# A graph network's first sweep: five tiles of column 0 brought forward, and the orders around them moved

### What is the reference?

```python
h = relu(layernorm(x)); d = rsqrt(adj.sum(axis=1) + 1e-6)
out = (adj * d[:, None] * d[None, :]) @ (h @ W0 + b0)           # layer 0
x = x + relu(batchnorm(out) * gamma + beta)
h = relu(layernorm(x)); h = swish((adj @ h) @ W1 + b1)           # layer 1
x = x + swish((adj @ h) @ W1 + b1)
h = relu(layernorm(x)) @ W2 + B2                                 # layer 2
mask = (adj < 0.5) & ~eye; r = where(mask, adj, 1)
x = x + where(mask, exp(-(1/r - 1/mu)**2 / (2*sigma**2)), 0) @ h
h = relu(layernorm(x)) @ W3; a = adj + eye; d3 = rsqrt(a.sum(1)) # layer 3
x = x + (d3[:, None] * a * d3[None, :]) @ h + b3
```

### What does the change do?

In the order of the loads, the tiles (2,0), (3,0), (4,0), (5,0) and (7,0) come directly behind row 0 and ahead of row 1. VectorE sums each of them alone into `partial` (`row_part`, two shorter adds) and adds that into its row's sum later (one 512-wide add); these five rows have seven other tiles. Their layer-0 products are made alone in a PSUM bank, copied to SBUF by ScalarE (`spill`) and added at the row's evacuation. Each row's product (i, i-1) moves behind the fold of row i, but (2,1) stays ahead of fold 2. The inputs' `norm`, `scale`, `transpose` and `support` stand at other places of the row; the bias on `support0` is added by VectorE (`input_bias`) and no longer by GpSimd. Tile (0,2) is used in the first sweep, too. The first sweep has 12 tile buffers for loads (three of them in `weights`) where it had 10.

```diff
@@ -47,10 +47,14 @@
 TINY = 1e-18
 CUTOFF = 0.5
 LAST_ROW_AFTER = (L0, 0, 4)
-HALVED_VISITS = (NP - 1, 2 * NP - 1, 3 * NP - 1)
-X_PAIR_BEHIND_VISIT = {NP - 1: 1, 2 * NP - 1: 2, 4 * NP - 1: 3}
-FIRST_ROW = ("norm 0 norm 1", "scale 0 transpose 0", "scale 1 support 0", "transpose 1 support 1", "", "", "", "")
-INPUT_ORDERS = {0: ("norm",), 4: ("scale", "transpose"), 5: ("support",)}
+PARTED = (2, 3, 4, 5, 7)
+HALVED_TILES = ((0, 0), (1, 1), (2, 2))
+X_PAIR_BEHIND = {(0, 0): 1, (2, 4): 2, (4, 3): 3}
+FIRST_ROW = ("norm 0 norm 1", "scale 0 transpose 0", "scale 1 support 0", "transpose 1 support 1", "", "", "bias 0 bias 1", "")
+COLUMN_ORDERS = {2: "product 0 0 norm 2", 3: "product 2 0", 4: "scale 2 product 3 0", 5: "product 4 0 transpose 2",
+                 7: ""}
+SECOND_ROW = ("", "product 5 0 support 2", "", "product 7 0", "", "", "", "")
+INPUT_ORDERS = {1: ("norm",), 3: ("scale",), 5: ("transpose",), 6: ("support",)}
 LN_SLOTS = 8
 LAST_BUT_ONE = (NP - 1, NP - 2)
 
@@ -83,12 +87,12 @@
 
 def early_layer0(i, j):
 
-    return j == i + 1 and i < 3
+    return j == i + 1 and i < 3 or (i, j) == (0, 2)
 
 
 
 STAGES = {
-    IN: [(0, "norm"), (0, "scale"), (0, "transpose"), (0, "support")],
+    IN: [(0, "norm"), (0, "scale"), (0, "transpose"), (0, "support"), (0, "bias")],
     "batch_norm": [(0, "bn_apply"), (2, "untranspose"), (2, "norm"), (3, "scale")],
     L1A: [(2, "dense")],
     L1B: [(1, "dense"), (2, "norm"), (4, "transpose"), (6, "support")],
@@ -106,6 +110,9 @@
     fresh_last = lambda i, rest: [*range(i - 1), *rest, *range(max(i - 1, 0), i)]
     rows = [(i, j, False, j <= i or early_layer0(i, j)) for i in up
             for j in ([0] if i == 1 else []) + fresh_last(i, range(NP - 1, i, -1))[:7 if i != 1 else 6] + [i]]
+    parted = [t for t in rows if t[0] in PARTED and t[1] == 0]
+    rows = [t for t in rows if t not in parted]
+    rows[NP:NP] = parted
     l0 = [(i, j, True, False) for i in up for j in range(i + 1, NP) if not early_layer0(i, j)]
 
     l1a = [(i, j, True, False) for j in up for i in (0, 1)] + [(1, 0, False, True)]
...
@@ -239,7 +246,9 @@
             self.readers["ht"][panel.ht] = s.e
             made_by = ("small", s.e)
             if layer == IN:
-                self.made["support", i] = s.e
+                panel.e = s.e
+        elif what == "bias":
+            self.emit("input_bias", i=i, e=panel.e)
         if (layer, what) in MAKES:
             of, time = MAKES[layer, what]
             self.made_by[of, i] = made_by
@@ -261,40 +270,53 @@
                 what, i = words.pop(0), int(words.pop(0))
                 if what == "product":
                     j = int(words.pop(0))
-                    self.product(visit_of[i, j], L0, i, j, "chain")
+                    self.product(visit_of[i, j], L0, i, j, "spill" if i in PARTED and j == 0 else "chain")
                 else:
                     assert inputs[i].stages[0][1] == what, (what, i)
                     self.stage(inputs[i])
 
+        for i, j, _, _ in rows:
+            visit_of[i, j] = len(self.visits)
+            self.visits.append(Step("visit", i=i, j=j))
+
         for i in range(NP):
+            row = [j for r, j, _, _ in rows if r == i and not (i in PARTED and j == 0)]
             if i == 0:
                 orders = FIRST_ROW
+            elif i == 1:
+                orders = SECOND_ROW
             else:
-                todo = [f"product {i} 0", f"product {i - 1} {i - 1}"][::1 if i > 1 else -1]
-                todo += [f"product {i - 2} {i - 1}"] if i >= 2 and early_layer0(i - 2, i - 1) else []
-                todo += [f"product {i} {j}" for j in range(1, i)]
+                todo = [f"product {i - 1} {i - 2}"] if i != 3 else []
+                todo += [f"product {r} {i - 1}" for r in range(i - 1, -1, -1) if r == i - 1 or early_layer0(r, i - 1)]
+                todo += [f"product {i} {j}" for j in range(0 if i not in PARTED else 1, i - 1 if i != 2 else i)]
                 orders, given = [], 0
-                for n in range(NP):
-                    upto = -(-(n + 1) * len(todo) // NP) if n < NP - 1 else len(todo)
-                    upto = upto if n >= NP - 2 else min(upto, len(todo) - 1)
+                for n in range(len(row)):
+                    upto = -(-(n + 1) * len(todo) // len(row)) if n < len(row) - 1 else len(todo)
+                    upto = upto if n >= len(row) - 2 else min(upto, len(todo) - 1)
                     inputs_now = [f"{what} {i + 1}" for what in INPUT_ORDERS.get(n, ()) if i + 1 < NP]
+                    inputs_now += [f"bias {i}"] if n == 2 else []
                     orders.append(" ".join(todo[given:upto] + inputs_now))
                     given = upto
-            for n, (_, j, _, _) in enumerate(rows[NP * i:NP * i + NP]):
-                v = len(self.visits)
-                self.visits.append(Step("visit", i=i, j=j))
-                visit_of[i, j] = v
-                s = self.emit("row_add", visit=v, i=i, n=n, last=n == NP - 1)
+            for n, j in enumerate(row):
+                s = self.emit("row_add", visit=visit_of[i, j], i=i, n=n, last=n == len(row) - 1)
                 s.before = self.row_visit if n else None
-                self.row_visit = v
+                s.next_is_last = n == len(row) - 2
+                self.row_visit = visit_of[i, j]
                 self.row_adds += n > 0
                 s.adds = self.row_adds
-                if n == NP - 1:
+                if s.last:
                     self.emit("fold", i=i)
                     self.emit("degrees", i=i)
                     self.made_by[L0, i] = ("scaled", i)
                 run(orders[n])
+                if i == NP - 1 and s.last:
+                    run(f"product {i} {i - 1}")
+            if i == 0:
+                for n, r in enumerate(PARTED):
+                    self.emit("row_part", visit=visit_of[r, 0], i=r, n=n)
+                    run(COLUMN_ORDERS[r])
         self.last_row = visit_of[NP - 1, NP - 1]
+        self.first_visits = len(self.visits)
 
     def run_due(self):
 
@@ -323,12 +345,15 @@
         key = (kind, layer, i)
         if key not in self.groups:
             taken = [g.bank for g in self.groups.values()]
-            free = [(kind, b) for b in range(MAIN_BANKS if kind == "main" else CHAIN_BANKS)]
+            if kind == "spill":
+                free = [("main", 0), ("main", MAIN_BANKS - 1)]
+            else:
+                free = [(kind, b) for b in range(MAIN_BANKS if kind == "main" else CHAIN_BANKS)]
             if kind == "chain" and layer == L0:
 
                 free += [("main", MAIN_BANKS - 1)]
             free = [b for b in free if b not in taken]
-            bank = min(free, key=lambda b: (b[0] != kind, self.bank_user.get(b, (kind, 0))[1]))
+            bank = min(free, key=lambda b: (b[0] != kind, self.bank_used.get(b, 0)))
             self.groups[key] = Step("group", bank=bank, products=0, bank_free=self.bank_user.get(bank, (kind, 0)))
         g = self.groups[key]
         g.products += 1
@@ -346,7 +371,10 @@
         n = self.count[kind]
         self.count[kind] += 1
         self.bank_user[g.bank] = (kind, n + 1)
-        if kind == "chain" and layer == L0 and held_to_the_end(i):
+        self.bank_used[g.bank] = k + 1
+        if kind == "spill":
+            self.emit("spill", i=i, bank=g.bank, k=k)
+        elif kind == "chain" and layer == L0 and held_to_the_end(i):
             s = self.emit("layer0_evacuate", i=i, bank=g.bank, k=k, chain_count=n + 1)
             s.held = True
         elif kind == "chain":
...
@@ -481,8 +511,11 @@
     def run(self):
         all_sweeps = sweeps()
         for main, chain, tiles in all_sweeps:
-            for i, _, m, ch in tiles:
+            for i, j, m, ch in tiles:
                 held = main == L0 and held_to_the_end(i)
+                if chain == L0 and i in PARTED and j == 0:
+                    self.size["spill", L0, i] = 1
+                    continue
                 for key, on in ((("main", main, i), m and not held), (("chain", chain, i), ch), (("chain", L0, i), held)):
                     self.size[key] = self.size.get(key, 0) + on
         for n, (main, chain, tiles) in enumerate(all_sweeps):
...
@@ -588,6 +621,9 @@
         def psum(name):
             return ctx.enter_context(nc.psum_tensor(name, [P, PANEL], fp32))
 
+        flat = [b[:, n, :, :].rearrange("p b n -> p (b n)") for b in (silu, scratch) for n in range(2)]
+        spilled = dict(zip(PARTED, [sums_t[:, 0, :], sums_t[:, 1, :]] + flat))
+
         banks = {("main", b): psum(f"main_{b}") for b in range(MAIN_BANKS)}
         banks.update({("chain", b): psum(f"chain_{b}") for b in range(CHAIN_BANKS)})
         small = [psum(f"small_{b}") for b in range(SMALL_BANKS)]
...
@@ -746,15 +792,8 @@
             nc.gpsimd.affine_select(out=ident[:, :], in_=ident[:, :], compare_op=ALU.not_equal, fill=1.0, base=0,
                                     pattern=[[-1, P]], channel_multiplier=1).then_inc(consts_made, 1)
```

(83 more changed lines are left out.)

### What does the profiler show before the change?

The page is one execution under the profiler, slowest core; times in us unless marked ns, Lnnn a source line. Parts: engine busy times, 40 slices in busy tenths (PEclk is TensorE's granted clock), DMA queues, the critical chain, the costliest instruction groups (busy, mean ns, idle before and its releaser), DMA issues.

```text
span 1231.5 us, 8782 instructions
## 1 busy us (share of the span) xinstructions
PE 1174.3 (95%) x3077; PEld 548.5 (45%) x3077; DVE 746.7 (61%) x808; ACT 624.9 (51%) x478; POOL 128.4 (10%) x85
## 2 busy tenths in 40 slices
PE   1689999998999999999999999999999999999998
PEld 1344444444444444444445444444444444444444
DVE  6999980115766666667655777787466767731113
ACT  2122210003968888778757677988338486710000
POOL 4433410011500000000001000000111000000000
PEclk9899999998999999999999999999999999999999
DMA  9999988975697797578798444455765765658871
GB/s 360 419 420 421 421 329 296 371 273 184 214 398 297 284 362 287 188 278 328 281 391 346 166 174 167 171 206 191 289 251 217 266 230 204 227 206 308 301 276 35
DMA packets 52433, 339.74 MB, mean 276 GB/s; under 512 B 5766, under 2 KB 10791, under 8 KB 12071
## 3 DMA queue, kind: packets, MB, share of 16 engines
q1 hardware_dynamic: 42480, 304.11, 65.3%
q10 hardware_dynamic: 9910, 35.08, 7.1%
HBM read 306.64 MB, written 32.52 MB: 275 GB/s over the span
## 4 chain that ended last, share of the span: by engine, by line
PE 85%; DVE 5%; ACT 4%; DMA 3%; issue 2%; POOL 1%; SPq 0%; DVEq 0%; ACTq 0%
PE main L1247 52%; PE chain L1247 29%; DMA tiles<-in_adj_dram 3%; PE small L1262 2%; DVE weights L1180 1%; POOL d L785 1%; DVE recips L1182 1%; ACT recips L922 1%; DVE weights L1187 1%; PE small L1289 1%; ACT recips L923 1%; PE main L1297 1%; ACT operand_a L873 0%; PE small L1281 0%; DVE recips L1022 0%
## 5 line engine op out<-in xcount | busy, mean ns | idle before, releaser
L1247 PE MATMUL main<-tiles,operand_b 128*128 128x512 f32 x792 | 349.6, 595 | 0.1
L1247 PE MATMUL chain<-tiles,operand_b 128*128 128x512 f32 x688 | 310.7, 597 | 4.8 <-ACT operand_b L847 4.8
L1247 PEld LDWEIGHTS main<-tiles,operand_b 128*128 128x128 f32 x792 | 149.2, 191 | 178.6 <-issue 178.0
L1247 PE MATMUL main<-tiles,operand_a 128*128 128x512 f32 x512 | 227.2, 596 | 0.5 <-ACT operand_a L866 0.5
L1247 PEld LDWEIGHTS chain<-tiles,operand_b 128*128 128x128 f32 x688 | 130.2, 191 | 164.4 <-issue 163.0
L1180 DVE TENSOR_TENSOR weights<-tiles,recips 128x2048 f32<-128x2048 f32 x64 | 147.0, 2297 | 91.0 <-ACT recips L923 74.3
L1187 DVE SCALAR_TENSOR_TENSOR weights<-tiles,recips 128x2048 f32<-128x2048 f32 x64 | 148.0, 2313 | 73.8 <-ACT recips L932 73.8
L931 ACT ACTIVATE recips<-recips,radial 128x2048 f32<-128x2048 f32 x64 | 128.0, 2000 | 81.3 <-DVE recips L1182 75.8
L1247 PEld LDWEIGHTS main<-tiles,operand_a 128*128 128x128 f32 x512 | 97.0, 191 | 118.2 <-issue 118.2
L1182 DVE SCALAR_TENSOR_TENSOR recips<-weights,recips 128x2048 f32<-128x2048 f32 x64 | 146.7, 2292 | 2.2
L922 ACT ACTIVATE recips<-tiles,tiny 128x2048 f32<-128x2048 f32 x64 | 127.5, 1993 | 34.5 <-DVE weights L1187 33.7
(11 more groups left out here) (117 smaller groups left out, 570.6 us busy)
## 6 DMA issues: line engine op xcount, KB each, us to landing
tiles<-in_adj_dram SPq DMA_DIRECT2D x247, 1024.0 KB, 6.7
kept_weights<-weights ACTq DMA_DIRECT2D x29, 1024.0 KB, 7.4
weights<-kept_weights SPq DMA_DIRECT2D x29, 1024.0 KB, 4.9
weights<-in_adj_dram SPq DMA_DIRECT2D x9, 1024.0 KB, 10.1
tiles<-in_adj_dram SPq DMA_DIRECT2D x6, 512.0 KB, 21.4
x<-in_x_dram SPq DMA_DIRECT2D x4, 512.0 KB, 16.7
weights<-degrees ACTq DMA_DIRECT2D x1, 2048.0 KB, 10.6
out_dram<-scratch ACTq DMA_DIRECT2D x7, 256.0 KB, 4.0
```

Source lines behind the costliest of these rows:

```text
L1247: last = nc.tensor.matmul(bank[:, :], operand_of[s.layer][:, B * s.j + b, :], moving[:, b, :], start=s.first and b == 0, stop=s.last and b ...
```

### How long did it take before?

| | |
|---|---|
| median of 3 runs | 1235.43 us (1232.84 to 1237.3) |
| profiled execution, its own time | 1233.28 us |
| its span in the trace | 1231.5 us |
| TensorE (PE) busy | 1174.3 us, 95% |
| VectorE (DVE) busy | 746.7 us, 61% |
| ScalarE (ACT) busy | 624.9 us, 51% |
| GpSimd (POOL) busy | 128.4 us, 10% |
| HBM read, written | 306.64 MB, 32.52 MB |
| chain that ended last | PE 85%, DVE 5%, ACT 4%, DMA 3%, issue 2%, POOL 1% |

### What was expected?

The prediction took TensorE, busy 95% of the span, as the limit, with VectorE pacing early folds. Removing 8.8 us and adding 8.1 to 10.1 us gave about -0.7 to +1.3 us: 1236 us, range 1230 to 1241.

### What happened to the run time?

Change in run time: -0.39%.

The changed kernel takes 1231.01 us (median of 14 runs, 1229.02 to 1232.16), the kernel before in the same comparison 1235.36 us (14 runs, 1232.7 to 1237.53). The ratio is 0.9961, with a 95% interval of 0.9951 to 0.9970: faster by 0.39% (the two medians alone give 0.9965). A second comparison gave 0.9974 (0.9965 to 0.9983). The profiled execution took 1230.79 us (span 1229.1 us).

What follows compares the result with a forecast made beforehand.

Steps and rivals of the forecast that it cites:

- Fold 1 comes 12.5 us later, near 66.8 us: Between folds 0 and 1, five added loads of 2.5 us each were to delay fold 1 from 54.29 to near 66.8 us.
- TensorE waits about 2 us at fold 1, at full clock: Ahead of fold 1, five early products (17.5 us) were to leave about 2 us of wait and no low clock.
- VectorE's adds then pace the folds, with 20.2 us a row: Behind fold 1, VectorE was to set the pace: some 20.2 us a parted row, against 21.2 before.
- Some 2 us of wait at fold 2: Fold 2 was expected at 87 us, some 2 us after TensorE is ready.
- An operand comes 4.1 us behind its fold: Product (2,2), now directly behind fold 2, was to wait 4.1 us for its operand, the latency seen before.
- Perhaps 2 us of low clock behind fold 2: Behind the added waits, a low TensorE clock was to cost perhaps 2 us.
- Six waits of 0.6 to 2.3 us up to 110 us: TensorE's remaining idle time up to 110 us before the change; only 1.7 us of a late scale's wait counted as removed.
- later rows limited by TensorE in both kernels: Later rows were to have TensorE as limit with the same work, carrying the early difference of -0.7 to +1.3 us to the end.
- the sum: Removed 8.8 us against added waits and low clock of 8.1 to 10.1 us: about -0.7 to +1.3 us.
- The strongest other way, 1230 us: Quicker VectorE and operand scaling, no clock drop, most of 8.8 us won: 1230 us; no own chance, faster overall 0.25.
- the 8.8 us at fold 1 and the late scale: Expected removal: 4.2 us wait and 2.9 us low clock around fold 1, plus 1.7 us of a late scale's wait.
- my terms at folds 1 and 2: Added waits of 2, 2 and 4.1 us at folds 1 and 2, perhaps 2 us low clock: 8.1 to 10.1 us.

### Why was the prediction wrong?

The forecast was 1236 us, no change, with 1230 to 1241 as its range and a gain of over 0.3% given one chance in four; the time was 1231.0 against 1235.4 us, a gain of 0.39% (0.30 to 0.49), and 0.26% (0.17 to 0.35) in a second comparison. The time lies inside the range, but the direction was missed.

**The main cause.** The changed kernel gains on the first 180 us, between the fold of row 0 (TensorE's sum over the partitions, from which row 0's factor `d` is made) and the transposition of `d` at the end of this part. There TensorE idles 11.3 us instead of 14.4. What went away are not the waits for folds, which the early products seem made to fill: those grew from 4.2 to 7.7 us. It is the many short waits between folds, for operands and for input panels, which fell from 10.0 to 3.6 us. (A *product* is one tile of `adj` times a panel of the operand; the *panels* are the input's, normalised, scaled, transposed and multiplied by the weights. "Others" below are all of TensorE's waits in the stretch but those for folds.)

| kernel | ratio to before | 95% interval | fold 0 to transposition of `d` | waits for folds | others |
|---|---|---|---|---|---|
| before | 1 | | 178.85 us | 4.2 us | 10.0 us |
| norm behind the first add, bias on VectorE, alone | 0.9989 | 0.9977 to 1.0001 | 175.60 us | 4.3 us | 8.1 us |
| the change without these two | 0.9982 | 0.9971 to 0.9994 | 176.97 us | 8.4 us | 3.4 us |
| the change without the early column and the early (0,2) | 1.0009 | 0.9997 to 1.0020 | 178.17 us | 10.3 us | 5.1 us |
| the same with (1,0) ahead of fold 1 | 1.0027 | 1.0013 to 1.0041 | 181.23 us | 10.5 us | 4.0 us |
| the whole change | 0.9961 and 0.9974 | 0.9951 to 0.9970, 0.9965 to 0.9983 | 176.50 and 175.56 us | 7.7 and 7.2 us | 3.6 and 2.7 us |

The table shows what does what. Norm and bias, moved alone, end the short waits for operands behind the folds (four of 0.3 to 0.6 us). The rest of the change, without them, ends those for input panels (4.6 us), as a product or a fold now stands between a panel's transposition and its support, and leaves 1.4 us of waits for operands behind folds. But the same order without the early column makes TensorE wait 10.3 to 10.5 us for folds, and nothing is won: in the rows of eight the product (i,0) did not need the newest operand and filled TensorE behind each fold; when (i, i-1) takes that place and nothing else is brought forward, TensorE runs dry ahead of folds that had no wait (2.55 or 4.91 us at fold 3; 1234.4 and 1237.7 us in all). The early column brings these waits back to 7.2 to 8.4 us, and takes 1 us off the first operand's wait (2.0 us with it, 3.0 without).

How much each half is worth is less certain. By the ratio, norm and bias alone bring 0.11% (its interval holds 1) and the rest of the change 0.18%; together 0.29%, between the whole change's 0.26% and 0.39%. On the stretch they don't add up: 3.25 and 1.88 us against 2.35 and 3.29 us for the whole, so there norm and bias alone do as much as the whole change. No run tries the early (0,2) or the two added tile buffers alone; both kernels without the early column have these buffers and gain nothing.

Point by point:

- *Fold 1 comes 12.5 us later, near 66.8 us.* Right: 67.00.
- *TensorE waits about 2 us at fold 1, at full clock; 4.2 us of wait and 2.9 us of low clock go away.* Wrong, and in the direction of too much gain: it waited 5.79 us, the fold took 1.86 and the product behind it 5.22 us. TensorE was there at 61.2 us, sooner than at the 64.8 us of the forecast (66.8 less 2), since it began sooner (first product at 36.98, 38.25 before) and the product that had stood behind each panel's transpose and support now stood between them.
- *VectorE's adds then pace the folds, with 20.2 us a row.* Its role was right, its size wrong: 18.8 us. I left out that the last add ahead of a fold ran against GpSimd: ahead of folds 2 and 3 it took 1.64 us before and 0.69 after, with the bias gone from GpSimd.
- *Some 2 us of wait at fold 2.* Right: 1.87.
- *An operand comes 4.1 us behind its fold, a new wait of 4.1 us.* Wrong: 2.6 us (fold 2 ends at 87.61, the product starts at 90.21), and a support stands in that time, so 1.60 us of wait. I took the old latency over, although the change moves what makes it long: `d` fell from 2.8 to 1.2 us on average.
- *Perhaps 2 us of low clock behind fold 2.* It came: 6.42 us for the product, 2.7 above its usual 3.67.
- *Six waits of 0.6 to 2.3 us up to 110 us, and later rows limited by TensorE in both kernels.* This is the step that failed. The trace has five such waits (0.78, 2.31, 0.78, 0.78 and 0.59 us). I named them as "the rest", took 1.7 us of the largest into the sum, put the others at nothing without a reason and took the later rows to have none. In fact all of them went, with those behind the later folds: 2.3 us for the scale, three of 0.78 us for `rows_t`, the transposed panel (2.3 us), four of 0.3 to 0.6 us for an operand (2.0 us), and 1.4 of the first operand's 3.4 us: 8.0 us where the sum had 1.7.
- *The strongest other way, 1230 us: VectorE and the operand's scaling are quicker, no clock drop comes, and most of the 8.8 us at fold 1 and the late scale stays won.* Near in number, and right on the quicker row and operand; but the low clock came at both folds, and the waits for folds grew. So the nearness is in part luck.

So my terms at folds 1 and 2 made too good a picture (up to 10.1 us of waits and low clock expected, 5.79 + 1.87 + 1.60 of wait and about 2.5 + 2.75 of low clock measured, 14.5 us), and the gain comes from terms that the sum left out. With the 7.1 us that stood at fold 1 before and the 8.0 us of short waits, these rows give 0.6 us less; the stretch is 2.35 us shorter, and the other 1.7 us are not traced to a row (the first product is 0.3 us shorter, and each wait costs a little more than its idle time, as told below).

**What `d` waited for.** Between a fold and its operand GpSimd raises four elements per partition to a power, which gives `d`. VectorE and GpSimd before, around fold 2 (timelines):

```profile
77.49 2.29 DVE L1019 TENSOR_TENSOR recips<-weights,tiles 128x2048 f32<-128x2048 f32 x1
79.89 11.88 DVE L1022 TENSOR_TENSOR recips<-recips,tiles 128x2048 f32<-128x2048 f32 x5
```

```profile
78.00 2.65 POOL L785 TENSOR_TENSOR d<-deg_in,minus_half 128x4 f32<-128x4 f32 x1 [2.57 <-ACT row_sum L843]
```

and after:

```profile
86.42 2.28 DVE L1062 TENSOR_TENSOR recips<-tiles 128x2048 f32<-128x2048 f32 x1
88.62 0.86 DVE L1021 BATCH_NORM_STATS2 ln_stats<-x 128x6 f32<-128x128 f32 x4
```

```profile
87.96 1.61 POOL L824 TENSOR_TENSOR d<-deg_in,minus_half 128x4 f32<-128x4 f32 x1 [11.43 <-ACT row_sum L882]
```

Either time `d` starts during a wide add of VectorE and ends about 0.9 us behind it (79.78 to 80.65; 88.70 to 89.57). Before, the norm's statistics came first, so the row's wide add began just ahead of `d` (77.49 and 78.00; 98.73 and 98.75 at fold 3, where `d` took 3.14 us). In the changed kernel, with the norm behind the row's first add, `d` from fold 2 on meets the end of that add, or the statistics, which have one input. Where `d` meets only such small work it takes 1.0 us. The Trainium skill's page "SBUF — State Buffer", section "Who interferes with whom", says that a VectorE instruction with two SBUF inputs contends with a GpSimd instruction that reads SBUF, and that the ports they share are an exclusive lock; the trace agrees, with 1.0 us alone and 2.4 to 3.1 us beside such adds. It isn't the norm's place alone: with norm and bias as before the change and the rest changed, `d` took 1.01 us behind fold 2, because TensorE took the fold while VectorE was at its statistics, and `d` began at 88.57 us, just ahead of the next wide add at 88.63. Its mean there was 1.49 us, against 2.8 before, 1.6 with norm and bias moved alone and 1.2 with the whole change. So how much of `d`'s shortening is the norm's and how much the timing of the folds isn't settled; nor was the earlier scale tried alone.

**What stays open.** The pair of profiles differs by 2.35 us on the first stretch and 2.4 in span, the medians by 4.35. Executions of one kernel differ by more than that: before 1232.3 to 1238.6 us with granted clocks of 0.980 to 0.994. The profile before is one of the quick ones (1233.28 us), that after is near its median (1230.79). Part of the spread shows in the eight profiles of this case: behind the transposition of `d` four take 1019.5 to 1019.7 us, and the other four 1021.3 to 1022.8; just these four have a granted clock of about 0.9 from 680 to 700 us or from 760 to 775 us, the slowest in both. Profiles of the kernel before and of the changed kernel are among the four quick ones, and a second profile of the changed kernel is the slowest, so this comes and goes with the kernel unchanged. How often it happens in each kernel, and so how much of the 4.35 us comes from it, is open. So is in which executions a slow product occurs at the folds.

### What carries over to other kernels?

Add up the short waits of a stretch, too: nine waits under 3.5 us made 10 of the 14 us to be won here, and the one long wait that the change appears to aim at only grew. And look at both kinds of wait after a change of order: without the early column the short waits fell to 4 to 5 us as well, but the waits for folds rose by 6 us. When a latency is taken over from the profile before, ask first what is in it and whether the change moves that; here a four-element power on GpSimd had been held by VectorE's two-input adds. And product order and load order are one decision: moving (i, i-1) behind its fold without other work ahead of it lost the whole gain (1234.4 us, with (1,0) also behind its fold) or more (1237.7 us).

### What did the runs show of the hardware?

- The low clock came back after less idle time than I had allowed for. Before, TensorE idled 4.23 us and the product behind the fold took 5.69 us instead of 3.67, while behind the 2.31 us wait it stayed at 3.60; after, waits of 1.87 and 1.60 us, with a fold and a support of 1.05 and 1.14 us between them, were followed by a product of 6.42 us, in a window with a granted clock of 0.71 (the second profile: waits of 3.23 and 0.74 us, a product of 5.74 us). The Trainium skill's page "TensorE: Matmul & The Clock Gate", section "A second HAM failure mode: psum-queue depth-cycling", tells of a kernel in which frequent short pauses between groups of matmuls let the clock swing between its two levels; the trace has one such fall, behind the two short waits.
- Each wait costs TensorE a little more than its idle time: products that follow each other start 3.43 us apart, the one behind a wait takes 3.51 us to the next (102.53 to 106.04 before).
- A four-element power on GpSimd lasted until about 0.9 us behind the end of the two-input add of VectorE that it met, and 1.0 us beside the statistics. In turn VectorE's 512-wide add took 1.64 instead of 0.69 us beside GpSimd's add of the bias.

The window of the changed kernel that holds the product behind fold 2 (length, busy, granted clock, DMA share, GB/s):

```profile
90.00:100.00 10.00, 9.79 (x17) 0.71 1.01 422
```
